# An MoE block behind a channel gate: the routing stage on pairs of images, and the residual kept in DRAM

**Profile.** One profiled execution on the slowest core, in us unless ns is written; L12 is line 12 of the kernel. 1 busy time (PEld: TensorE's weight loads), 2 busy tenths in 40 slices (PEclk: granted clock), 3 DMA queues, 4 the chain that ended last, 5 costly groups with the idle time before them and its releaser, 6 DMA issues.

```text
span 1549.9 us, 44389 instructions
## 1 busy us (share of the span) xinstructions
PE 1247.9 (81%) x13752; PEld 1078.7 (70%) x13753; DVE 1199.9 (77%) x3621; ACT 739.0 (48%) x1472; POOL 681.5 (44%) x616
## 2 busy tenths in 40 slices
PE   2873666666766643999999999999999999999665
PEld 1342444454544433999999999999999999999654
DVE  5469999988999976888888888888887777777543
ACT  1373555645555631555555555555554444444333
POOL 0036556554656562444444444444444444444200
PEclk9975756665656655999999999999999999999866
DMA  6021232333333211221111111111111111111399
GB/s 174 30 79 58 103 103 104 101 107 99 104 101 106 85 68 37 63 71 53 48 46 45 47 46 46 45 46 48 46 45 44 38 35 38 42 40 32 114 396 358
DMA packets 94498, 127.65 MB, mean 82 GB/s; under 512 B 17178, under 2 KB 65586, under 8 KB 94456
## 3 DMA queue, kind: packets, MB, share of 16 engines
q1 hardware_dynamic: 64248, 72.00, 15.2%
q0 software_dynamic: 17280, 34.13, 6.1%
q10 hardware_dynamic: 12928, 20.97, 3.7%
HBM read 57.42 MB, written 54.65 MB: 72 GB/s over the span
## 4 chain that ended last, share of the span: by engine, by line
PE 66%; DVE 14%; issue 7%; ACT 6%; DMA 5%; POOL 1%; DVEq 1%; SPq 1%; ACTq 0%; POOLq 0%
PE banks L598 8%; PE banks L597 8%; PE banks L596 8%; PE banks L588 8%; PE banks L589 8%; PE banks L590 8%; DMA arena<-expert_out 4%; PE banks L520 3%; DVE arena L799 3%; PE banks L534 3%; ACT arena L707 2%; PE banks L550 2%; ACT arena L690 2%; DVE small L799 1%; PE banks L611 1%
## 5 line engine op out<-in xcount | busy, mean ns | idle before, releaser
L1206 POOL DMA_INDIRECT expert_out<-arena x284 | 387.2, 1363 | 472.6 <-DVE arena L802 424.7
L596 PE MATMUL banks<-weights,arena 128*128 x2272 | 399.9, 219 | 0.0
L598 PE MATMUL banks<-weights,arena 128*128 x2272 | 399.9, 219 | 0.0
L597 PE MATMUL banks<-weights,arena 128*128 x2272 | 399.9, 219 | 0.0
L1185 POOL DMA_INDIRECT sorted_rows<-arena,pos x256 | 261.8, 1023 | 291.4 <-issue 158.6
L799 DVE TENSOR_TENSOR arena<-arena 128x1024 f16<-128x1024 f32 (+2 forms) x325 | 363.0, 1117 | 11.0
L752 ACT ACTIVATE arena<-banks 128x1024 f32<-128x1024 f32 x284 | 290.8, 1024 | 127.6 <-PE banks L590 127.0
L588 PE MATMUL banks<-arena,weights 128*128 128x256 f16 (+1 forms) x1504 | 336.2, 247 | 0.0
L589 PE MATMUL banks<-arena,weights 128*128 128x256 f16 (+1 forms) x1504 | 336.1, 247 | 0.0
L590 PE MATMUL banks<-arena,weights 128*128 128x256 f16 (+1 forms) x1504 | 336.0, 247 | 0.0
L1127 DVE CAST arena<-arena 128x1024 f16<-128x1024 f32 x284 | 201.0, 708 | 136.4 <-ACT arena L752 136.4
(11 more groups left out here) (142 smaller groups left out, 1843.9 us busy)
## 6 DMA issues: line engine op xcount, KB each, us to landing
arena<-sorted_rows SPq DMA_DIRECT2D x284, 66.0 KB
arena<-in_x SPq DMA_DIRECT2D x32, 512.0 KB, 3.8
residual<-arena SPq DMA_DIRECT2D x32, 512.0 KB, 3.0
arena<-expert_out SPq DMA_DIRECT2D x32, 512.0 KB, 6.7
out<-arena ACTq DMA_DIRECT2D x32, 512.0 KB, 6.0
expert_out<-arena POOLq DMA_INDIRECT x284
residual<-in_L_ffn_W ACTq DMA_DIRECT2D x8, 512.0 KB, 10.0
sorted_rows<-arena,pos POOLq DMA_INDIRECT x256
```

The lines of the kernel that those rows point to most:

```text
L596: pe.matmul(o, a, hi, start=False, stop=False, skip_group_check=True)
L597: pe.matmul(o, b, hi, start=False, stop=False, skip_group_check=True)
L598: return pe.matmul(o, a, lo, start=False, stop=c == FC - 1, skip_group_check=True)
L1206: pool.indirect_dma_start(tokens_dram[:, :], bass.IndirectOffsetOnAxis(ap=row_in[s][:, n, TOKEN:TOKEN + 1].bitcast(U32), axis=0), expert_o ...
```

**Timings so far.**

| what | value |
|---|---|
| time, median of 3 runs | 1550.99 us (1549.6 to 1552.32) |
| profiled execution | 1551.72 us, span 1549.9 us |
| busy over the span: PE, DVE, ACT, POOL | 81%, 77%, 48%, 44% |
| busy from 400 to 500 us (routing): PE, DVE, ACT, POOL | 69.85, 91.01, 56.82, 56.16 us |
| granted TensorE clock there | 0.62 of full speed |
| busy from 800 to 1000 us (tiles): PE, DVE | 200.00, 164.31 us |
| granted TensorE clock there | 1.00 |

**Computes.**

```python
def _conv(x, w1, b1, w2, b2):                 # a gate per pixel and channel
    s = jnp.mean(x, axis=1)
    h = relu(s[:, None] * w1v[None, :, None, None] + b1[None, :, None, None])   # 8 hidden units
    return x * sigmoid(einsum('bkhw,ck->bchw', h, w2m) + b2[None, :, None, None])

def _ffn(xt, Wr, br, ln_g, ln_b, W1, b1, W2, b2):   # 8 experts, D = 128, H = 512
    top_p, top_idx = top_k(softmax(xt @ Wr + br), 2)
    weights = top_p / top_p.sum(-1, keepdims=True)
    xn = (xt - mu) * rsqrt(var + 1e-5)
    xe = xn[None] * ln_g[:, None] + ln_b[:, None]
    y = einsum('enh,ehd->end', gelu(einsum('end,edh->enh', xe, W1) + b1[:, None]), W2) + b2[:, None]
    return (weights[..., None] * take(y, top_idx)).sum(1)

x = x + _conv(_ln_c(x), ...)                  # x: 32 x 128 x 32 x 32, layer norm over channels
t = tokens(x)                                 # 32 images x 1024 tokens x 128
t = t + _ffn(_ln_t(t), ...)
out = images(t)
```

**Modification.** The routing stage now takes a pair of images (DUO = 2) per turn. The small VectorE steps (the norms' statistics and roots, the choice of the experts, the places) run once on tiles twice as wide; the large ones (gating, statistics) still run for each image. LEAD, the number of norm steps ahead of the first step of the choice, goes from 3 to 14. Placing now runs in turn with gating and statistics, one turn later than before. The loops are written out. The buffers of the stage lie in the SBUF space of the residual; x1 is stored to DRAM and read back into that space during tile rounds 5 to 12, four images per round.

```diff
+RELOAD_ROUND = 5
+RELOADS_PER_ROUND = 4
...
-LEAD = 3
+LEAD = 14
+DUO = 2
+DUOS = IMAGES // DUO
+DB = DUO * NB
...
+        x1_dram = nc.dram_tensor("residual_copy", (IMAGES, P, HW), F32).ap()
...
+        xin = [scratch(HW) for _ in range(DUO)]
+        ln = [[scratch(HW).rearrange("p (k c) -> p k c", k=NB) for _ in range(DUO)] for _ in range(2)]
+        gate = [scratch(HW) for _ in range(DUO)]
+        rows = [scratch(DB * ROW).rearrange("p (k c) -> p k c", k=DB) for _ in range(2)]
+        xn_ch = [scratch(512) for _ in range(2)]
+        gate_w = scratch(NB * C)
+        gate_in = scratch(DUO * P)
+        gate_h = scratch(DUO * P)
+        onehot, picked = (scratch(DB * NP).rearrange("p (k n) -> p k n", k=DB) for _ in range(2))
+        signed = scratch(DB * NP // 2).bitcast(BF16).rearrange("p (k n) -> p k n", k=DB)
...
+            for h in range(-1, DUOS):
+                if has(h + 2):
+                    for a in range(DUO):
+                        sp.wait_ge(xt_ready, DUO * (h + 1) + a + 1)
+                        sp.dma_start(xin[a], x_img[DUO * (h + 2) + a]).then_inc(x_in[a], 16)
+                if has(h):
+                    for a in range(DUO):
+                        sp.wait_ge(x1_steps, (DUO * h + a) * K_X1 + X1_STEPS)
+                        sp.dma_start(x1_dram[DUO * h + a], ln[h % 2][a].rearrange("p k c -> p (k c)")).then_inc(x1_saved[h % 2], 16)
...
-            with sp.Fori(1 + PAD_ROUNDS, PAIRED) as i:
+            for i in range(1 + PAD_ROUNDS, PAIRED):
                 for s in range(UNROLL):
                     slot_rows(i, s)
+                    image = (i - RELOAD_ROUND) * RELOADS_PER_ROUND + s
+                    if i >= RELOAD_ROUND and s < RELOADS_PER_ROUND and image < IMAGES:
+                        sp.dma_start(residual[:, image * HW:(image + 1) * HW], x1_dram[image]).then_inc(x1_loaded, 16)
...
+            def rank_tokens(h):
+                pe.wait_ge(route_steps, (h + 1) * K_ROUTE)
+                wait(pe, rank_steps, h * K_RANK)
+                for a in range(DUO):
+                    pe.matmul(rank[:, a, 0:NB, :], before_bf, signed[:, NB * a:NB * (a + 1), :], start=True, stop=False,
+                              skip_group_check=True)
                     for b in range(NB):
-                        mm = pe.matmul(rank[:, b + 1:NB + 1, :], ones_bf,
-                                       signed[:, b:b + 1, :].broadcast_to([P, NB - b, NP]),
+                        mm = pe.matmul(rank[:, a, b + 1:NB + 1, :], ones_bf,
+                                       signed[:, NB * a + b:NB * a + b + 1, :].broadcast_to([P, NB - b, NP]),
                                        start=False, stop=b == NB - 1, skip_group_check=True)
-                    mm.then_inc(rank_ready, 1)
-                if has(g, 1):
-
-                    wait(pe, gate_ready, g * 2 + 2)
-                    pe.wait_ge(hidden_ready, g + 2)
-                    if first(g, -1):
+                mm.then_inc(rank_ready, 1)
+
+            def turn_hidden(h):
+                wait(pe, xn_copied, 2 * DUO * (h - 1))
+                pe.wait_ge(norm_steps, (h + 1) * K_NORM)
+                for a in range(DUO):
+                    mm = pe.transpose(turned[:, a * P:(a + 1) * P], gate_in[:, a * P:(a + 1) * P], ident)
+                mm.then_inc(hidden_turned, 1)
+
+            def gate_logits(h, a):
+                n = (DUO * h + a) * 2
+                wait(pe, gate_ready, n)
+                if a == 0:
+                    pe.wait_ge(hidden_ready, h + 1)
+                    wait(pe, route_steps, (h - 2) * K_ROUTE + 1)
+                for half in range(2):
+                    pe.matmul(z[:, half, :], gate_h[:, a * P:(a + 1) * P], gate_w[:, half * 512:(half + 1) * 512],
+                              start=True, stop=True).then_inc(z_ready, 1)
+
+            for h in range(-1, DUOS + 2):
+                if has(h - 2):
+                    rank_tokens(h - 2)
+                if has(h + 1) and h + 1 > 0:
+                    turn_x(h + 1, 0)
+                if has(h - 1):
+                    if h == 1:
                         pe.wait_ge(prep_act, E)
+                    turn_xn(h - 1, 0, 0)
+                    turn_xn(h - 1, 0, 1)
+                    pe.wait_ge(gate_ready, 2 * DUO * min(h + 1, DUOS))
+                    route_tokens(h - 1, 0, 0)
+                if has(h + 1) and h + 1 > 0:
+                    turn_x(h + 1, 1)
+                if has(h - 1):
+                    route_tokens(h - 1, 0, 1)
                     for half in range(2):
-                        pe.matmul(z[:, half, :], gate_h, gate_w[:, half * 512:(half + 1) * 512],
-                                  start=True, stop=True).then_inc(z_ready, 1)
-                if has(g):
-
+                        turn_xn(h - 1, 1, half)
                     for half in range(2):
-                        pe.wait_ge(xn_ready, g * 2 + half + 1)
-                        wait(pe, xn_copied, g * 2 + half)
-                        for b in range(4):
-                            mm = pe.transpose(turned[:, b * P:(b + 1) * P], rows[q][:, 4 * half + b, 0:C], ident)
-                        mm.then_inc(xn_turned, 1)
-                    wait(pe, rank_steps, g * K_RANK)
-                    for half in range(2):
-                        pe.wait_ge(xn_copied, g * 2 + half + 1)
-                        for b in range(4):
-                            mm = pe.matmul(logits[:, half * 4 + b, :], xn_ch[half][:, b * P:(b + 1) * P], router[:],
-                                           start=True, stop=True)
-                        mm.then_inc(logits_ready, 1)
-                if first(g):
+                        route_tokens(h - 1, 1, half)
+                if has(h + 1):
+                    turn_hidden(h + 1)
+                    for a in range(DUO):
+                        gate_logits(h + 1, a)
+                if h == 0:
...
+            for h in range(-1, DUOS + 2):
+                if has(h - 2):
+                    act.wait_ge(route_steps, (h - 1) * K_ROUTE)
+                    nc.scalar.activation(share, margin, ACT.Tanh, scale=0.5).then_inc(share_ready, 1)
+                if has(h - 1):
+                    p = h - 1
+                    act.wait_ge(norm_steps, (h + 1) * K_NORM)
+                    wait(act, scattered[p % 2][0], p // 2 * 16 * NB)
+                    norm_x1(p, 0, 0)
+                    norm_x1(p, 0, 1)
+                    copy_xn(p, 0, 0)
+                    wait(act, scattered[p % 2][1], p // 2 * 16 * NB)
+                    norm_x1(p, 1, 0)
+                    copy_xn(p, 0, 1)
+                    norm_x1(p, 1, 1)
+                    copy_xn(p, 1, 0)
+                    copy_xn(p, 1, 1)
+                if has(h + 1):
+                    p = h + 1
+                    act.wait_ge(norm_steps, p * K_NORM + LN1_STEPS)
+                    wait(act, x1_saved[p % 2], p // 2 * 16 * DUO)
+                    norm_x(p, 0, range(0, 4))
+                    act.wait_ge(hidden_turned, p + 1)
+                    nc.scalar.activation(gate_h, turned[:, 0:DUO * P], ACT.Relu).then_inc(hidden_ready, 1)
+                    norm_x(p, 0, range(4, NB)).then_inc(ln_ready, 1)
+                    tanh(p, 0)
+                    norm_x(p, 1, range(NB)).then_inc(ln_ready, 1)
+                    tanh(p, 1)
...
+            def place(h):
+
+                q = h % 2
+                s = Steps(dve, rank_steps, h, K_RANK)
+                dve.wait_ge(rank_ready, h + 1)
+                s.do(tt(two_rows[:, 1, :], two_rows[:, 0, :], rank[:, 0, NB, :], ALU.add))
+                yield s
+                s.settle()
+                by_image = picked.rearrange("p (a k) n -> p a k n", a=DUO)
+                s.do(tt(by_image, rank[:, :, 0:NB, :], two_rows.unsqueeze(2).broadcast_to([P, DUO, NB, NP]), ALU.add))
+                yield s
                 s.settle()
                 s.do(tt(picked, picked, onehot, ALU.mult))
-                s.do(tt(next_row[:], next_row[:], rank[:, NB, :], ALU.add))
-                s.settle()
-                s.do(dve.tensor_reduce(pos_f[:], picked, AX.X, ALU.add))
-                s.settle()
-                s.do(dve.tensor_copy(pos[q][:], pos_f[:]))
-
-                dve.wait_ge(share_ready, g + 1)
+                yield s
+                s.do(tt(two_rows[:, 0, :], two_rows[:, 1, :], rank[:, 1, NB, :], ALU.add))
+                yield s
+                s.settle()
+                s.do(dve.tensor_reduce(pos_f, picked, AX.X, ALU.add))
+                yield s
+                s.settle()
+                s.do(dve.tensor_copy(pos[q], pos_f))
+
+                dve.wait_ge(share_ready, h + 1)
                 half = 0.5 / WSCALE
-                s.do(dve.tensor_scalar(rows[q][:, :, WA:WA + 1], share[:].unsqueeze(2), half, half, ALU.mult, ALU.add))
-                s.do(dve.tensor_scalar(rows[q][:, :, WB:WB + 1], share[:].unsqueeze(2), -half, half, ALU.mult, ALU.add))
```

(203 more changed lines are left out.)

210 lines of the change are left out of this document (71 added, 139 removed).

**Predicted.** The prediction took the issue of many short VectorE instructions to bound the routing stage's small steps, with TensorE busy throughout the tile stage. 1551 - 43 (pairs) + 15 (drain) - 8 (start) gave about 1515 us, range 1478 to 1550.

**Outcome.** New time over old: 0.972, so faster.

The changed kernel takes 1507.53 us (median of 4 runs, 1502.78 to 1513.11); the kernel before took 1550.65 us in the same comparison. The ratio is 0.972, with a 95% interval from 0.968 to 0.977: 43 us faster. The profiles are of one execution each (1551.7 us before, 1512.2 us after), so the differences read from them add up to 39.7 us and not to 43.

What follows compares the result with a forecast made beforehand.

Steps and rivals of the forecast that it cites:

- Small steps bound by their number: Routing stage, VectorE: issue of many short instructions bounds the small steps; 51 steps for two images fall from 12.7 to about 8.3 us.
- 27 us for a pair, held up by TensorE's order: Routing stage: VectorE would need about 25 us per pair, but TensorE's strictly ordered work makes it about 27 us.
- 43 us saved by 16 pairs in the steady stage: Routing stage: 1.3 us less for an image, so 16 pairs save about 43 us.
- A drain 15 us longer: Before the first tile: 16 last scatters instead of 8 add 10 us, the deeper pipeline some 5 us more.
- 8 us saved at the start, where more gate work hides behind the weight load: Start of the kernel: more gate work hides behind the weight load, worth perhaps 8 us.
- Reading the residual back costs nothing: Tile stage: 32 read-backs of 512 KB fall where transfers are lightly used, counted as nothing.
- The way to the other side, TensorE's order holding a pair at 30 us: Routing stage: ordered waits hold pairs at 30 us or more, longer drain added, about 1566 us; chance of slower 0.13.

**Why the prediction was right, and where its steps were wrong.**

The main cause is that the small VectorE steps run once for two images. With these steps alone issued in halves again, as for single images, and everything else of the change kept, the kernel took 1548.9 us, against 1507.5 us with the change and 1549.7 us for the kernel before run beside it. So within the new order this part is worth 41 us, and the new order without it gains nothing.

- **Small steps bound by their number: right for one step, too hopeful for the whole row of them.** The prediction took about 1.05 ns for each further element on top of a fixed cost. A step on 16 elements measured 173 ns, against 164 ns on 8; one on 448 took 625 ns, against 394 on 224. The Trainium skill ("VectorE: DVE Perf Modes", section "The TRN2 errata — SBUF-src ops pay a fixed extra latency per instruction") says that a vector operation pays a fixed cost however few its elements; by that rule, doubling the width of a tiny step is nearly free, and the trace agrees with 173 against 164 ns. But the norms and the choice of a pair were to take 8.3 us and 1.5 us for the steps that run ahead alone, 9.8 us, and took 11.2 us without their wait for the router's products and 12.7 us with it. Two images had taken 13.7 us. The larger share of a pair's 3.5 us came from the rest of the turn (gating, statistics, placing): 14.5 us instead of 17.0 us. It contains the two waits for ScalarE's gate, 0.65 us each, that the kernel before had there; in the changed kernel they are gone.
- **27 us for a pair, held up by TensorE's order: right.** It measured 27.3 us. VectorE is busy 85 to 88 of 100 us instead of 91; from 200 to 500 us it waits for the router's products 19.5 us instead of 6.1. One premise held only in part: the gate matmul took the 3.8 us that the prediction counted for each image in the first image of a pair, and 1.98 us in the second.
- **43 us saved by 16 pairs in the steady stage: the size was off.** The saving per pair was 3.5 us and not 2.7, since two images took 30.8 us and not 29.7: intervals of 14.8 and 15.9 us alternate. The 14 pairs from image 4 to image 31 saved 51.2 us. The first two pairs saved nothing.
- **A drain 15 us longer: its size was off, and so was its cause in part.** The time from the last choice of experts to the first tile grew by 9.6 us, from 23.9 to 33.5 us. The scatters of the last turn did take 21.4 us instead of 10.7, but before they were hidden behind VectorE's work on the table of starts, which came last; now the scatters come last, and the DMA queue waits 8.0 us for them. Placing a pair is also slower to begin: the first scatter starts 6.5 us after the choice instead of 4.3.
- **8 us saved at the start, where more gate work hides behind the weight load: wrong.** The start came out 1.0 us longer. The gate work of the second pair did not hide: the first matmul of the bias part of the weight folding began at 64.8 us instead of 55.6, so the folding moved back by 9 us. Against it stands something that the prediction had not seen at all. In the kernel before, one VectorE step of 24 elements lasted 17.28 us while GpSimd did eight subtractions, and this lay in the start. The change does them earlier, while VectorE waits for TensorE. With only these subtractions put back behind the scatters of the first two turns, the changed kernel took 1527.7 us, 20 us more; the stall then fell behind the start, which stayed at 153.4 us. So the start of the pair schedule is far dearer than forecast: without a stall it is as long as the old one with it.
- **Reading the residual back costs nothing: right.** The tile stage took 831.7 us before and 830.7 us with the 32 transfers in it.
- **The way to the other side, TensorE's order holding a pair at 30 us: it did not come, but it is near.** With a lead of 3 norm steps instead of 14, a pair takes 30.7 us and the kernel 1558.4 us. With that lead the wide steps gain nothing; leads between 3 and 14, and single-image steps with a lead of 3, were not run.

That the total came so near is in part luck, since the misses cancelled. The forecast sum was 36 us less. In the profiled execution it is 39.7 us less: 51.2 us saved where 43 were forecast, 1.0 us lost at the start where 8 were to be saved, 9.6 us lost in the drain where 15 were forecast, and 0.9 us lost in the two later stages.

With both the wide steps and the place of the subtractions undone, the changed kernel took 1566.6 us, 16 us above the kernel before. That is the price of pairing without its two savings. Its trace, 13.0 us longer than that of the kernel before, shows it in the start (162.7 us instead of 152.3, though the stall lies behind it; the folding begins 14.6 us later) and between the last choice and the first tile (34.1 us instead of 23.9). The images between them gain 4.5 us in spite of a stall of 16.5 us, the two later stages 3.1 us. Writing out the routing stage's loops alone in the kernel before gave 1551.8 us against 1549.7 and has no part in the gain. The same subtractions moved early in the kernel before, without pairs, gave 1556.8 us against 1550.1: there VectorE had work to do just then, and the stall only came earlier.

**What to carry to other kernels.**

Where an engine spends its time on many tiny dependent steps, try to widen them over two units of work, and count the price of the larger unit at the start and in the drain, where something that was hidden can come to be last. Set the order of interleaved chains by the wait of the later one: here a lead of 14 steps instead of 3 was worth 51 us. Look in the timeline for single instructions that last a hundred times their usual time, and for what another engine does meanwhile; place such work where the victim waits anyway.

**What the runs showed of the hardware that was not expected.**

While GpSimd ran tensor operations of 2.1 us each on SBUF tiles, some VectorE steps on SBUF tiles did not run beside them. In three kernels one step was held for 16.5 to 17.3 us, until the last of the eight subtractions ended; it had two tiles in SBUF as inputs each time. With the subtractions early in the kernel before, one step was held per subtraction, for 2.0 to 2.1 us instead of about 0.2, and one short step passed between two of them; one of the held steps had a single input tile (24 elements, converted to int32). VectorE's statistics ran unhindered: on PSUM tiles eight in 1.68 us at 111.20 us of the changed kernel's trace, as elsewhere, and on SBUF tiles four in 0.87 us at 185.84 us of the trace with the subtractions put back, as elsewhere. The Trainium skill ("SBUF — State Buffer", section "Terms", on the shared port pair) says that VectorE and GpSimd share a pair of ports with an exclusive lock, held for a whole instruction, and that the loser is blocked; the trace agrees with the steps of 2.1 us, while the 17.28 us of one step show that a waiting engine can also miss its turn for eight instructions in a row. What decides between the two was not tested, and the step of 17.28 us began 0.58 us ahead of the first subtraction in the trace, which is left open too.

TensorE's granted clock changes within a pair, and the same matmuls follow it. The gate matmuls of a pair's two images, from the changed kernel's timeline:

```profile
423.39 3.75 PE L527 MATMUL banks<-residual 128*128 128x512 f32 x4 [0.52 <-issue]
...
427.83 1.98 PE L527 MATMUL banks<-residual 128*128 128x512 f32 x4 [0.69 <-ACT residual L709]
```

The windows of just these matmuls, the clock third from the right:

```profile
423.39:427.14 3.75, 3.75 (x4) 1.14 (x4) 3.48 (x15) 1.89 (x5) 2.84 (x4) 0.50 0.17 56
427.83:429.81 1.98, 1.98 (x6) 0.93 (x7) 1.91 (x7) 1.98 (x7) 1.58 (x2) 1.00 0.20 68
```

The first run at the 1.2 GHz level and take 3.75 us, the second at the 2.4 GHz level and take 1.98 us. Read in windows of half a microsecond, the level fell near 410.2 us, behind the transpositions for the router and the router products from 408.05 us on, and rose near 427.2 us, at the end of the first image's gate matmuls, which an idle stretch from 419.8 to 422.2 us had preceded. From 150 to 485 us 12 of 13 pairs show 3.75 and 1.98 us; in one, at 313.5 us, both images' matmuls took 3.75 us. In the kernel before they took 3.0 to 3.8 us from 200 to 450 us. What sets the level was not tested, but an estimate from one image's row is good for one of the two only.
